# Expert weights that stay in place between blocks of one expert, and fewer casts in the second attention

## The diff under test

- Expert 0 is no longer cast to DRAM. Its eight tiles are loaded from float32 straight into the ring (`pool_first`), behind the last casts: four ahead of the routing, four behind the first block's tokens. That leaves 112 casts, of which the second attention gets 14 in place of 28, and the dense part 40.
- A block's weights now always use the same eight slots. From the second block on, a block whose expert is that of the block before gets an index out of bounds, for which the gather moves nothing, so the weights stay; each gather waits until the block before has used its tile. The routing constants give expert 0 at least one block.
- The wait for all casts is replaced, at each block below 8, by one for the experts up to that block's number. The next tokens and bias are issued behind all eight weight tiles of the block, not after the fourth.
- The gate values go into one tile of 32 columns.
- In the output stage the projection has three pairs of PSUM banks, its evacuation runs three tiles behind in place of two, and `Wout` is loaded into a slot that the experts don't use.
- `DIRECT`, with its code for float32 gathers, is empty.

```diff
@@ class Ctx
-        s["we"] = [[nc.dram_tensor(f"we{w}{g}", [NE * 128, 8192], BF16, kind="Internal").ap()
+        s["we"] = [[nc.dram_tensor(f"we{w}{g}", [NE * 128 - 128, 8192], BF16,
+                                    kind="Internal").ap()
                     for g in range(4)] for w in range(2)]
...
@@ class ExpertCast
-        self.jobs = [(w, g, e, r) for e in range(NE) for w in range(2) for g in range(4)
+        self.jobs = [(g, e, r) for e in range(1, NE) for g in range(8) if g not in self.DIRECT
                      for r in range(2)]
...
-    def over(self, eng):
-        for j in range(2):
-            eng.wait_ge(self.done[j], 16 * len(self.jobs) // 2)
+    def known(self, eng, e):
+
+        n = len([j for j in self.jobs if j[1] <= e])
+        for k in range(2):
+            if n > k:
+                eng.wait_ge(self.done[k], 16 * len(range(k, n, 2)))
...
@@ class Route
+        ve.tensor_tensor(self.same[:, 1:16], self.ix[:, 1:16], self.ix[:, 0:15], ALU.is_equal
+                         ).then_inc(v, 1)
+        ve.tensor_scalar(self.ixp[:, :], self.ix[:, :], rc[:, self.P:self.P + 1], None, ALU.add,
+                         ALU.bypass).then_inc(v, 1)
+        ve.wait_ge(v, 42)
+        ve.scalar_tensor_tensor(self.ixp[:, 1:16], self.same[:, 1:16], 1024.0,
+                                self.ixp[:, 1:16], ALU.mult, ALU.add).then_inc(v, 1)
+        ve.wait_ge(v, 43)
+        ve.tensor_scalar(c["idxs"][:, :], self.ixp[:, :], 128.0, None, ALU.subtract, ALU.bypass
+                         ).then_inc(v, 1)
...
@@ class Moe
     def pool(self):
-        b, gp = self.b, self.b.gp
-        self.d.over(gp)
-        gp.wait_ge(self.d.gate_st, 16)
-        self.cast.over(gp)
+        b, gp, d = self.b, self.b.gp, self.d
+        for g in range(4):
+            gp.wait_ge(d.up_mm, (b.NTC - 1) * 32 + 8 * g + 8)
+            self.pool_first(g)
+        d.over(gp)
+        gp.wait_ge(d.gate_st, 16)
         self.route.experts_known(gp)
         self.pool_bias(0)
         self.route.over(gp)
         self.pool_tokens(0)
-        for j in range(NB):
+        for g in range(4, 8):
+            self.pool_first(g)
+        for j in range(1, NB):
+            self.pool_tokens(j)
+            self.pool_bias(j)
+            if j < NE:
+                self.cast.known(gp, j)
             for g in range(8):
                 self.pool_weights(j, g)
-                if g == 3 and j + 1 < NB:
-                    self.pool_tokens(j + 1)
-                    self.pool_bias(j + 1)
...
+    def pool_first(self, g):
+
+        b, d = self.b, self.d
+        src = b.i["fWe1" if g < 4 else "fWe2"].tensor
+        b.gp.dma_start(out=d.weights(g)[:, :],
+                       in_=bass.AP(src, (g % 4) * NE * 128 * 8192, [[8192, 128], [1, 8192]])
+                       ).then_inc(d.w_ld[d.slot(g)], 16)
+
     def pool_weights(self, j, g):
-        d, gp = self.d, self.b.gp
-        L = 8 + 8 * j + g
-        if L >= 8 + d.RING:
-            before, g0 = divmod(L - d.RING - 8, 8)
-            u0 = self.b.NTC + before
-            if g0 < 4:
-                gp.wait_ge(d.up_mm, u0 * 32 + 8 * g0 + 8)
-            else:
-                gp.wait_ge(d.dn_mm, u0 * 4 + g0 - 4 + 1)
-        self.b.gather(d.weights(L)[:, :], self.b.s["we"][g // 4][g % 4],
-                      self.b.c["idxw"][:, j:j + 1], NE * 128).then_inc(d.w_ld[d.slot(L)], 16)
+        b, d, gp = self.b, self.d, self.b.gp
+        u = b.NTC + j - 1
+        if g < 4:
+            gp.wait_ge(d.up_mm, u * 32 + 8 * g + 8)
+        else:
+            gp.wait_ge(d.dn_mm, u * 4 + g - 4 + 1)
+        if g not in self.cast.DIRECT:
+            b.gather(d.weights(g)[:, :], b.s["we"][g // 4][g % 4], b.c["idxs"][:, j:j + 1],
+                     NE * 128 - 128).then_inc(d.w_ld[d.slot(g)], 16)
+            return
...
@@ class Output
+    BANKS = (0, 2, 6)
...
     def pool(self):
         b = self.b
-        b.gp.wait_ge(self.d.dn_mm, 4 * (b.NTC + NB - 1))
...
-        if tt >= 2:
-            pe.wait_ge(self.o_ev, tt - 1)
+        if tt >= 3:
+            pe.wait_ge(self.o_ev, tt - 2)
...
-                mm = pe.matmul(b.ps[(tt % 2) * 2 + half],
+                mm = pe.matmul(b.ps[self.BANKS[tt % 3] + half],
...
-            if it >= 2:
-                self.dve_out(it - 2)
+            if it >= 3:
+                self.dve_out(it - 3)
...
@@ def pool_program
-    cast.pool(28, 1)
+    cast.pool(14, 1)
     st["out2"].pool()
     st["dense"].pool_first()
     st["dense"].pool()
     cast.pool(cast.rest(), 1)
     st["moe"].pool()
     st["final"].pool()
```

More of the change, by code:

```diff
@@ L43, in route_consts @@
     e8, a16 = np.arange(8), np.arange(16)
-    f = [np.tile(256.0 * e8, 8),
+    f = [np.tile(np.where(e8 == 0, -1.0, 256.0 * e8), 8),
          (e8[None, :] <= e8[:, None]).reshape(-1),
@@ L121, in __init__ @@
         self.psb = [psb[:, j * 1024:(j + 1) * 1024] for j in range(8)]
-        self.last = {n: self.gp.to_reg(n - 1) for n in (NE * 128, T, NB * 256)}
+        self.last = {n: self.gp.to_reg(n - 1) for n in (NE * 128 - 128, NE * 128, NE * 512, T, NB * 256)}
         self.top = BASE
@@ L131, in __init__ @@
             ("idxw", [128, 16], I32), ("inv", [128, 32], I32), ("expert", [128, 16], F32), ("ginv", [128, 32], I32),
+            ("idxs", [128, 16], I32), ("idx4", [128, 16], I32),
             ("zero", [128, 128], BF16),
@@ L158, in sem, with gather @@
         return self.nc.alloc_semaphore(name)
-    def gather(self, out, src, index, n):
+    def gather(self, out, src, index, n, offset=0):
         return self.gp.indirect_dma_start(
             out=out, out_offset=None, in_=src,
-            in_offset=bass.IndirectOffsetOnAxis(ap=index, axis=0),
+            in_offset=bass.IndirectOffsetOnAxis(ap=index, axis=0), element_offset=offset,
             bounds_check=self.last[n], oob_is_err=False)
@@ L1200 @@
 class ExpertCast:
+    DIRECT = ()
     def __init__(self, b):
@@ L1212, in pool @@
         for n in range(self.n, self.n + count):
-            w, g, e, r = self.jobs[n]
+            g, e, r = self.jobs[n]
             if n >= depth:
                 b.gp.wait_ge(self.done[(n - depth) % 2], 16 * ((n - depth) // 2 + 1))
-            src = b.i["fWe1" if w == 0 else "fWe2"].tensor
+            src = b.i["fWe1" if g < 4 else "fWe2"].tensor
             b.gp.dma_start(
-                out=bass.AP(b.s["we"][w][g].tensor, (e * 128 + r * 64) * 8192,
-                            [[2048, 256], [1, 2048]]),
-                in_=bass.AP(src, ((g * NE + e) * 128 + r * 64) * 8192, [[2048, 256], [1, 2048]])
+                out=bass.AP(b.s["we"][g // 4][g % 4].tensor,
+                            ((e - 1) * 128 + r * 64) * 8192, [[2048, 256], [1, 2048]]),
+                in_=bass.AP(src, (((g % 4) * NE + e) * 128 + r * 64) * 8192,
+                            [[2048, 256], [1, 2048]])
             ).then_inc(self.done[n % 2], 16)
@@ L1283, in loaded @@
     def loaded(self, eng, L):
-        eng.wait_ge(self.w_ld[self.slot(L)], 16 * (L // self.RING + 1))
+        eng.wait_ge(self.w_ld[self.slot(L)], 16)
     def load(self, L):
@@ L1545, in __init__ @@
             b.here(f"rt_{nm}", [128, 8], F32) for nm in ("nb", "ends", "base"))
-        self.E, self.ix, self.rsel, self.bsel, self.kr, self.k, self.q = (
+        self.E, self.ix, self.rsel, self.bsel, self.kr, self.k, self.q, self.same, self.ixp = (
             b.here(f"rt_{nm}", [128, 16], F32)
-            for nm in ("E", "ix", "rsel", "bsel", "kr", "k", "q"))
+            for nm in ("E", "ix", "rsel", "bsel", "kr", "k", "q", "same", "ixp"))
         assert b.top <= dense.hid_at + 16 * KB
@@ L1650, in dve @@
                                 self.t64[0][:, 32:64], ALU.mult, ALU.add).then_inc(v, 1)
+        ve.tensor_tensor(self.same[:, 1:16], self.ix[:, 1:16], self.ix[:, 0:15], ALU.is_equal
[8 more added lines that the diff above has]
+                         ).then_inc(v, 1)
+        ve.tensor_scalar(c["idx4"][:, :], self.ixp[:, :], 4.0, None, ALU.mult, ALU.bypass
+                         ).then_inc(v, 1)
         ve.tensor_scalar(c["expert"][:, :], self.E[:, :], 7.0, None, ALU.min, ALU.bypass
                          ).then_inc(v, 1)
-        ve.wait_ge(v, 41)
+        ve.wait_ge(v, 46)
         ve.tensor_scalar(view(self.dense.sel, 0, [128, 16], [1, 128]),
@@ L1663, in over @@
     def over(self, eng):
-        eng.wait_ge(self.v, 42)
+        eng.wait_ge(self.v, 47)
 class Moe:
@@ L1676, in __init__ @@
         self.be = [b.here(f"be{j}", [128, 32], F32) for j in range(2)]
+        self.gs = b.here("gs", [128, 32], F32)
         assert b.top <= dense.moe_at + 15 * KB
@@ L1680, in __init__ @@
         self.y_st = [b.sem(f"m_y_st{j}") for j in range(3)]
-        self.gs = [b.here(f"gs{j}", [128, 2], F32) for j in range(2)]
-        assert b.top <= dense.moe_at + 15 * KB
-        self.gs_ld = [b.sem(f"m_gs_ld{j}") for j in range(2)]
+        self.gs_ld = b.sem("m_gs_ld")
     def pool(self):
-        b, gp = self.b, self.b.gp
```

(61 more changed lines are left out.)

## What the kernel has to compute

```python
    x = x + _L0_attn_ref(_layernorm(x, axis=-1), ...)       # causal, 16 heads
    x = x + _L0_ffn_ref(_layernorm(x, axis=-1), ...)
...
        h = _layer_norm(x + ctx @ Wo, ln1_g, ln1_b)         # ctx: relative attention
        ff = jax.nn.relu(h @ Wff1 + bff1) @ Wff2 + bff2     # 1024 -> 4096 -> 1024
        h = _layer_norm(h + ff, ln2_g, ln2_b)
        probs = jax.nn.softmax(h @ Wg, axis=-1)
        gate = probs.max(-1)
        disp = jax.nn.one_hot(probs.argmax(-1), NE, dtype=h.dtype)
        hid = jax.nn.relu(jnp.einsum('bsd,edf->besf', h, We1) + be1[None, :, None, :])
        eout = jnp.einsum('besf,efd->besd', hid, We2) + be2[None, :, None, :]
        moe = jnp.einsum('besd,bse->bsd', eout, disp) * gate[..., None]
        h = _layer_norm(h + moe, ln3_g, ln3_b)
        return h @ Wout
```

## The kernel as it stood

| What | Value |
|---|---|
| time, median of 3 (lowest to highest) | 3787.34 us (3770.99 to 3970.26) |
| profiled execution, its time | 3792.47 us |
| its span on the slowest core (core 7) | 3791.4 us |
| spans of the cores | 3600.3 to 3791.4 us |
| granted clock, mean of a core | 0.837 to 0.844 |
| busy on core 7: PE / ACT / DVE / POOL | 75% / 33% / 29% / 8% |
| software DMA queue (casts, loads, gathers) | 437.05 MB, 53.1% of 16 engines |
| chain that ended last: PE / DMA | 46% / 29% |
| of it, DMA `we<-fWe` (casts) | 13% |

### Its profile

One profiled execution on the slowest core, in us unless ns is written; L12 is line 12 of the kernel. 1 busy time (PEld: TensorE's weight loads), 2 busy tenths in 40 slices (PEclk: granted clock), 3 DMA queues, 4 the chain that ended last, 5 costly groups with the idle time before them and its releaser, 6 DMA issues.

```text
span 3791.4 us, 57726 instructions; the slowest of 8 cores (3600.3 to 3791.4 us)
## 1 busy us (share of the span) xinstructions
PE 2827.4 (75%) x21212; PEld 1626.2 (43%) x21212; DVE 1084.5 (29%) x2113; ACT 1257.4 (33%) x1909; POOL 295.6 (8%) x371
## 2 busy tenths in 40 slices
PE   6977666699554455699438999938978888989845
PEld 3434333344110333467215566625545555555422
DVE  3356544322664211121461323220000000000054
ACT  2247773211554233378112232302122122122121
POOL 0000000000000000000000000021121121121000
PEclk9967787899555566799779999969989999989967
DMA  7899999992788989987888887779567667577643
GB/s 140 125 131 112 109 110 204 219 111 56 272 290 227 141 152 168 164 212 200 186 202 163 145 148 137 142 179 341 208 251 286 218 253 294 209 258 262 219 145 121
DMA packets 268621, 711.84 MB, mean 188 GB/s; under 512 B 81992, under 2 KB 192952, under 8 KB 247872
## 3 DMA queue, kind: packets, MB, share of 16 engines
q0 software_dynamic: 47696, 437.05, 53.1%
q1 hardware_dynamic: 220656, 271.09, 25.0%
HBM read 742.17 MB, written 272.11 MB: 268 GB/s over the span
## 4 chain that ended last, share of the span: by engine, by line
PE 46%; DMA 29%; issue 6%; SPq 6%; DVE 5%; ACT 5%; another core or an unknown queue 2%; DVEq 0%; POOL 0%; ACTq 0%; POOLq 0%
DMA we<-fWe 13%; PE ps L1376 12%; PE ps L1385 11%; PE ps L328 8%; DMA a2sh<-bd 5%; SPq L612 5%; PE ps L645 3%; DMA bd<-bst 3%; PE ps L675 3%; PE ps L657 2%; ACT a1P L697 2%; PE ps L1933 2%; DMA lnx<-o1lf 2%; DMA h<-o2lf 2%
## 5 line engine op out<-in xcount | busy, mean ns | idle before, releaser
L1376 PE MATMUL ps<-hw,W 128*128 128x256 bf16 x5888 | 709.8, 282 | 162.9 <-ACT hidT L1791 99.1
L1376 PEld LDWEIGHTS ps<-hw,W 128*128 128x128 bf16 x5888 | 552.8, 100 | 314.2 <-issue 188.3
L1385 PE MATMUL ps<-W,hidT 128*128 128x512 bf16 x2944 | 639.3, 379 | 6.6 <-ACT hidT L1433 6.6
L1791 ACT ACTIVATE hidT<-ps,be 128x256 bf16<-128x256 f32 x480 | 226.1, 475 | 842.1 <-PE ps L1376 670.1
L1385 PEld LDWEIGHTS ps<-W,hidT 128*128 128x128 bf16 x2944 | 286.2, 98 | 357.0 <-issue 15.0
L697 ACT ACTIVATE a2P<-ps 128x1024 bf16<-128x1024 f32 (+1 forms) x320 | 277.2, 895 | 295.9 <-PE ps L657 291.4
L657 PE MATMUL ps<-c_ident,a2sh 128*128 128x128 bf16 x2176 | 207.0, 244 | 199.2 <-DMA a2sh<-bd 199.1
L697 ACT ACTIVATE a1P<-ps 128x1024 bf16<-128x1024 f32 (+1 forms) x320 | 263.8, 920 | 101.5 <-PE ps L645 98.7
L657 PEld LDWEIGHTS ps<-c_ident,a2sh 128*128 128x128 bf16 x2176 | 144.4, 108 | 276.1 <-issue 271.1
L1137 PE MATMUL ps<-rT,qv 64*128 64x512 bf16 (+3 forms) x640 | 142.7, 543 | 108.6 <-DVE bst L1184 103.2
L1217 POOL DMA_DIRECT2D we<-fWe x128 | 64.3, 503 | 1877.0 <-DMA we<-fWe 1427.8
(11 more groups left out here) (195 smaller groups left out, 2615.9 us busy)
## 6 DMA issues: line engine op xcount, KB each, us to landing
we<-fWe POOLq DMA_DIRECT2D x128, 1024.0 KB, 14.2
a2sh<-bd SPq DMA_DIRECT2D x96, 512.0 KB, 7.6
W<-fWff POOLq DMA_DIRECT2D x8, 2048.0 KB, 19.3
xin<-x SPq DMA_DIRECT2D x16, 512.0 KB, 8.2
bd<-zfill SPq DMA_DIRECT2D x32, 256.0 KB, 14.7
o1rs<-x SPq DMA_DIRECT2D x16, 512.0 KB, 18.0
x<-o1sm SPq DMA_DIRECT2D x16, 512.0 KB, 15.2
lnx<-o1lf SPq DMA_DIRECT2D x16, 512.0 KB, 13.9
```

Source lines behind the costliest of these rows:

```text
L1376: mm = self.b.pe.matmul(self.b.ps[fc % 2][:, 0:256], W[:, at: at + 128], hw[:, dc * 256: dc * 256 + 256], start=(dc == 0), stop=(dc == 7))
L1385: return self.b.pe.matmul(self.b.ps[4 + i][:, :], self.hid[:, fc * 256 + t2 * 128: fc * 256 + t2 * 128 + 128], W[:, at: at + 512], start=( ...
L1791: sc.activation(d.hid[:, fc * 256: fc * 256 + 256], b.ps[fc % 2][:, 0:256], AF.Relu, bias=self.be[j % 2][:, fc: fc + 1]).then_inc(d.relu, 1)
```

## On the chip

New time over old: 0.957, so faster.

The changed kernel takes 3657.3 us in the median of 4 runs (3606.18 to 3712.64), beside 3842.18 us for the kernel before in its runs by now. The ratio is 0.957, 95% interval 0.944 to 0.970: the kernel is faster. The profiled execution took 3606.49 us, with a span of 3605.3 us on core 3, now the slowest, where core 7 had 3791.4 us.

The account below looks back on a forecast made before the run. It took none of the three stages as bound by TensorE alone: DMA paced the second attention, waits the output. 90 + 90 - 40 + 45 = 185 us less, some 15 given back: 3615 us, range 3530 to 3710.

Parts of the forecast that it names:

- Second attention: Second attention, paced by DMA engines: with 14 casts the slow stretch ends about 165 us earlier, at nearly twice the pace; 90 us less.
- the 25 that it counted: Second attention of the kernel before: 25 casts started between 1246 and 1604 us, some 15 us apart.
- Block 0: First expert block: waits for float32 loads ahead of the second block's tokens; 40 us more, after 24 us from fewer casts.
- Seven blocks with kept weights: Expert blocks: same-expert blocks have no gathers, so 7 of 14 transitions get about 13 us shorter; 90 us less.
- the last block's 56.8 us: Last expert block, nothing gathered any more: 56.8 us from one down product to the next, against 69.3 us on average.
- Output: Last stage, 16 tiles of 13 us, a loop of waits: third PSUM pair saves about 3 us per tile; 45 us less.
- The strongest other way: Experts: 7 changes each wait 25 us longer, block 0 loses 80, attention gives only 30; 3877 us; slower had chance 0.02.
- 15 us given back for contention: Whole kernel: some 15 us of the predicted 185 us gain given back for contention that moves elsewhere.

## Review

### Why the prediction was right, and where its reasons were not

The main cause of the gain is the 14 casts that left the second attention. Measured, the kernel went to 0.957 of its time, and the slowest core's span from 3791.4 to 3605.3 us; of these 186 us the attention gave 118. With 28 casts put back there (and so 26 in place of 40 in the dense part) the attention ended at 1778 to 1808 us in place of 1670 to 1683, and the kernel took 3694 and 3701 us in place of 3606 to 3640. The expert blocks gave 82 us. They lose time where GpSimd issues gathers in a row during the up product, and that row got shorter; that the weights stay in place, as forecast, is not shown to have given anything.

- **Second attention, 90 us less expected, 118 measured at its end.** The mechanism was right: with casts, TensorE did 812 matmuls in 100 us, without them about 1500. The size was too low. The forecast let the slow stretch end 165 us sooner, for 11 casts, some 15 us apart, of the 25 that it counted; but all 14 that were taken out had stood in this stretch, and the last cast started 211 us sooner (1392.99 in place of 1603.84 us). And 812 was the pace of the last stretch alone; the two ahead of it had held 594 and 676. An estimate from these paces: some 1475 matmuls of the 211 us take 98 us at 1508 in 100 us, so 113 us are gained. The forecast's own figures (165 us, 812 and 1513 matmuls) give 76 us and not the 90 that it wrote.
- **Block 0, 40 us more expected net, 30 measured on the slowest core.** The mechanism was right. The first up product came 549.7 us after the dense start in place of 528.8, because the store of the gates (20.5 us) and the first tokens (36.3 us) wait behind float32 loads; 9 us more went to the second block's tokens. The Trainium skill, DMA: Bandwidth & Descriptors, section "Issuing engines are not separate DMA queues", says that DMAs started by different engines end on the same 16 DMA engines and interleave. The trace agrees: the store of the gates comes from SyncE, the loads from GpSimd, and the store took 20.46 us to land beside them, where it took 1.4 us with 28 casts put back in the attention, at a time when the DMA engines were busy for 0.02 of it. The size was right as well where no burst hides it: from the dense start to the end of block 0 it was 587 to 591 us on cores 0 to 3 before, and 630 to 634 us on cores 4 to 7 after, some 43 us more.
- **Seven blocks with kept weights, 13 us each, 90 us less: the sum was right and the step was wrong.** Blocks 1 to 14 took 978.8 us on the slowest core before and 897.0 after, 82 less. But the step "a block of the same expert has no gathers and so gets shorter", read from the last block's 56.8 us, failed twice. A kept block still issues its eight gathers, which only move nothing, and on the slowest core it took as long as one that changes weights (63.6 and 62.7 us). And gathers alone had not made the others long: in the execution of the kernel before, cores 0 and 1 gathered the same bytes and took 58.1 us a block on average. With the gathers of tokens, gates and bias moved under the down product, the kernel before came to 57.7 us a block at unchanged bytes (3631 to 3685 us in all), and the changed kernel to 57.7 or 57.8 us on all cores (3525 to 3529 us). Where a core lost time, the row of gathers in the up product was ten long before and is six long now, because the single tile for the gates took away a wait that had dammed them up, and tokens, gates and bias are issued elsewhere. That this is why a block on the die that loses time takes 64 us in place of 71 is the likely reading, but no run changed the length of the row alone. Whether it matters at all how often the weights move stays open: gathered again at every block, in the changed kernel's order, the kernel took 3646 us in one execution, beside 3606 to 3640.
- **Output, 45 us less expected, 17 measured.** The step that failed is the size: the third PSUM pair took most of the projection out of the stage's chain (39% before, 10% now), but a tile went from 13.0 us only to 12.0 on average (192.0 / 16), because the next residual load is issued behind the evacuation, now one tile later, and takes 6 us.
- **The strongest other way** named changes that wait 25 us longer, with tokens behind late gathers. On cores 6 and 7 every one of blocks 1 to 13, changes among them, took 57.6 to 58.0 us, so nothing waited. Its 80 us for block 0 were too much as well.

So the predicted 3615 us and the measured 3606 us of the profiled execution agree by luck: a gain taken too small (the attention, by 28 us), 15 us given back for contention that no row shows, and a block 0 that cost 10 us less met two gains taken too large (the output by 28 us, the expert blocks by 8). The right sum does not bear out the reason for the expert blocks.

The cause of the loss within a burst is shown as far as the place: gathers in a row, during hand-overs between TensorE and ScalarE. Whether their issue or their small transfers delay the hand-over is open, since every run moved both together. Open too is why it happens on the cores of one die in an execution and hardly on the other's, at gathers in a row on both: in these runs the place is needed for the loss, but it is not enough. In the profiled execution of before it was cores 4 to 7; in the fastest of the runs of before beside the experiments cores 0 to 3 were the longer ones (3716.5 to 3783.0 us, against 3578.7 to 3610.3), and in the changed kernel too. So part of what the slowest core gained in the expert blocks is that a different die was hit, and less hard: core 7 gained 166 us there, and core 0 lost 71.

### What to carry to other kernels

When stretches with and without some traffic differ, check whether the traffic's bytes or its issue goes with the loss: compare blocks and cores of the same execution that differ in one of them. Put gathers that GpSimd issues in a row where the other engines hand over rarely, and look for a wait in its queue that dams them up. A transfer with time to spare still costs the stage beside it, so place it where the stage isn't bound by DMA: 28 casts in place of 14 cost the second attention some 100 to 130 us by core, while 40 in place of 26 left the dense part as long as it was (470 and 472 us), though they ended later and held up the first block by 25 to 30 us.

### What the runs showed of the hardware

- An indirect gather costs GpSimd about 1.0 us (median 0.99), whether it brings 2 MB of weights, one gate value per partition, or, with its indices out of bounds, nothing. The Trainium skill, Perfetto Trace Analysis, section "DMA Instruction — SWDGE (GPSIMD)", says that the profiled end is that of making the descriptors and not of moving the data. The trace agrees: the changed kernel's weight gathers landed 9.2 us after their issue in the median, those that move nothing included. It adds that a gather that moves nothing takes GpSimd as long.
- From the modelled end of the last matmul of a group to the start of ScalarE's activation it is 0.10 us in the median, everywhere. Near bursts it reached 11.9 us on core 7 of the kernel before and 7.4 us on core 3 of the changed one; with the burst moved in the changed kernel, the longest was 0.8 us on any core. A burst alone does not do it: on cores 2 and 3 of the kernel before, with rows of 10 to 13 gathers in the up product, the longest was 0.45 us.
- Behind a wait of 2 to 3 us eight matmuls took 1.86 us in place of 1.03, at a granted clock of 0.50. Over the experts the granted clock of the slowest core was 0.93 before, and 0.99 in the kernel before with the burst moved.
